# Layer 1's expert down products as three fp16 products, with layer 1's engine programs in a new order

### What is the reference?

```python
def _L1_ffn_ref(x, router_W, router_b, sW1, sb1, sW2, sb2, eW1, eb1, eW2, eb2):
    ...
    shared = jax.nn.relu(xt @ sW1 + sb1) @ sW2 + sb2
    probs = jax.nn.softmax(xt @ router_W + router_b, axis=-1)
    top_p, top_i = jax.lax.top_k(probs, K)            # K = 3
    cw = jnp.zeros((n, E)).at[jnp.arange(n)[:, None], top_i].set(top_p)
    h = jax.nn.relu(jnp.einsum('nd,edh->neh', xt, eW1) + eb1)
    ye = jnp.einsum('neh,ehd->ned', h, eW2) + eb2
    routed = jnp.einsum('ned,ne->nd', ye, cw)
    return shared + routed
```

### Which lines change?

The down weight is split in halves along with the up weight, in one instruction over 256 columns on each engine, and the ring of split weights goes from four to three, freed by the down product. `hid` is rounded to fp16 by ScalarE (`hh`), and GpSimd makes its low half (`hl`); the down product is three fp16 matmuls for each token tile. The programs of all four engines in layer 1 have a new order; layer 0's are as they were.

```diff
@@ -100,7 +100,7 @@
             ("n1_stats", [P, NT, 6], F32), ("n1_mv", [P, NT, 2], F32), ("n1_var", [P, NT], F32),
             ("n1_power", [P, NT], F32), ("n1_rstd", [P, NT], F32), ("g1_rwh", [P, E1], F16),
             ("g1_rwl", [P, E1], F16), ("g1_row", [P, NO, wide], F32), ("cw1", [P, NO, NE1], F32),
-            ("a1_mx", [P, 2, NO, P], F16), ("e1_wh", [P, 4, C], F16), ("e1_wl", [P, 4, C], F16))}
+            ("a1_mx", [P, 2, NO, P], F16), ("e1_wh", [P, 3, 2, C], F16), ("e1_wl", [P, 3, 2, C], F16))}
 
     def sb(self, name, shape, dt=F32):
         return self.tiles[name]
...
@@ -1683,19 +1683,21 @@
 
     inner, out = bank[:, 5, 0:OWN], bank[:, 7, 0:OWN].rearrange("p (t c) -> p t c", t=NO)
     hid = m.sb("e1_hid", [P, 2, OWN])
-    wh = kept.sb("e1_wh", [P, 4, C], F16)
-    wl = kept.sb("e1_wl", [P, 4, C], F16)
-    s = m.sems("e1", "w_high w_low a_ready hid_done down_done accumulated")
+    hh = m.sb("e1_hh", [P, 2, OWN], F16)
+    hl = m.sb("e1_hl", [P, 2, OWN], F16)
+    wh = kept.sb("e1_wh", [P, 3, 2, C], F16)
+    wl = kept.sb("e1_wl", [P, 3, 2, C], F16)
+    s = m.sems("e1", "w_high w_low a_ready hid_done hid_high hid_low down_done accumulated")
 
     def scalar_split(act, e, w_loaded):
         w_loaded(act, e)
-        if e >= 4:
-            act.wait_ge(s["a_ready"], e - 3)
-        nc.scalar.activation(wh[:, e % 4], w["e1"][:, e, 0], ACT.Copy).then_inc(s["w_high"], 1)
+        if e >= 3:
+            act.wait_ge(s["down_done"], e - 2)
+        nc.scalar.activation(wh[:, e % 3], w["e1"][:, e], ACT.Copy).then_inc(s["w_high"], 1)
 
     def gpsimd_split(pool, e):
         pool.wait_ge(s["w_high"], e + 1)
-        nc.gpsimd.tensor_tensor(wl[:, e % 4], w["e1"][:, e, 0], wh[:, e % 4], ALU.subtract
+        nc.gpsimd.tensor_tensor(wl[:, e % 3], w["e1"][:, e], wh[:, e % 3], ALU.subtract
                                 ).then_inc(s["w_low"], 1)
 
     def tensor_up(pe, e):
@@ -1703,26 +1705,41 @@
         free(pe, min(e // 2 + 2, H // 2))
         if e >= 1:
             pe.wait_ge(s["hid_done"], e)
-        three_passes(nc, inner, wh[:, e % 4, :], wl[:, e % 4, :], xq["h"][:], xq["l"][:]
+        three_passes(nc, inner, wh[:, e % 3, 0], wl[:, e % 3, 0], xq["h"][:], xq["l"][:]
                      ).then_inc(s["a_ready"], 1)
 
     def scalar_relu(act, e):
         act.wait_ge(s["a_ready"], e + 1)
         if e >= 2:
-            act.wait_ge(s["down_done"], e - 1)
+            act.wait_ge(s["hid_low"], e - 1)
         nc.scalar.activation(hid[:, e % 2, :], inner, ACT.Relu, bias=w["e1_b"][:, e:e + 1]
                              ).then_inc(s["hid_done"], 1)
 
+    def scalar_hidden_high(act, e):
+        act.wait_ge(s["hid_done"], e + 1)
+        if e >= 2:
+            act.wait_ge(s["down_done"], e - 1)
+        nc.scalar.activation(hh[:, e % 2], hid[:, e % 2], ACT.Copy).then_inc(s["hid_high"], 1)
+
+    def gpsimd_hidden_low(pool, e):
+        pool.wait_ge(s["hid_high"], e + 1)
+        if e >= 2:
+            pool.wait_ge(s["down_done"], e - 1)
+        nc.gpsimd.tensor_tensor(hl[:, e % 2], hid[:, e % 2], hh[:, e % 2], ALU.subtract
+                                ).then_inc(s["hid_low"], 1)
+
     def tensor_down(pe, e):
-        pe.wait_ge(s["hid_done"], e + 1)
+        pe.wait_ge(s["hid_low"], e + 1)
         if e == 0:
             pe.wait_ge(route["acc_ready"], 1)
         else:
             pe.wait_ge(s["accumulated"], e)
         for t in range(NO):
             cols = slice(t * P, (t + 1) * P)
-            ins = nc.tensor.matmul(out[:, t, :], hid[:, e % 2, cols], w["e1"][:, e, 1],
-                                   start=True, stop=True)
+            nc.tensor.matmul(out[:, t, :], hh[:, e % 2, cols], wh[:, e % 3, 1], start=True, stop=False)
+            nc.tensor.matmul(out[:, t, :], hh[:, e % 2, cols], wl[:, e % 3, 1], start=False, stop=False)
+            ins = nc.tensor.matmul(out[:, t, :], hl[:, e % 2, cols], wh[:, e % 3, 1],
+                                   start=False, stop=True)
         ins.then_inc(s["down_done"], 1)
 
     def vector_accumulate(dve, e):
@@ -1738,7 +1755,8 @@
         ins.then_inc(s["accumulated"], 1)
 
     return {"scalar_split": scalar_split, "gpsimd_split": gpsimd_split, "tensor_up": tensor_up,
-            "scalar_relu": scalar_relu, "tensor_down": tensor_down,
+            "scalar_relu": scalar_relu, "scalar_hidden_high": scalar_hidden_high,
+            "gpsimd_hidden_low": gpsimd_hidden_low, "tensor_down": tensor_down,
             "vector_accumulate": vector_accumulate, "accumulated": s["accumulated"],
             "hid_done": s["hid_done"]}
 
```

The beginning of PE's program, and of ScalarE's and GpSimd's; the rest is reordered in the same manner, VectorE's too:

```diff
@@ -1909,127 +1927,127 @@
             att["tensor_key"](pe, 0)
             att["tensor_query"](pe, 0)
             att["tensor_scores"](pe, 0, 0)
+            tensor_logits(pe)
             att["tensor_values"](pe, 0)
-            tensor_logits(pe)
+            att["tensor_scores"](pe, 0, 1)
             att["tensor_query"](pe, 1)
-            att["tensor_scores"](pe, 0, 1)
             att["tensor_key"](pe, 1)
             att["tensor_row"](pe, 0)
             moe["tensor_up"](pe, 0)
             att["tensor_scores"](pe, 1, 0)
             att["tensor_transposed"](pe, 0, 0)
+            att["tensor_values"](pe, 1)
             moe["tensor_up"](pe, 1)
-            att["tensor_values"](pe, 1)
             att["tensor_scores"](pe, 1, 1)
             att["tensor_transposed"](pe, 0, 1)
+            att["tensor_query"](pe, 2)
             route["tensor_turn"](pe)
-            att["tensor_query"](pe, 2)
             att["tensor_key"](pe, 2)
             att["tensor_row"](pe, 1)
             route["tensor_bias"](pe)
             att["tensor_scores"](pe, 2, 0)
             att["tensor_transposed"](pe, 1, 0)
+            moe["tensor_down"](pe, 0)
             att["tensor_values"](pe, 2)
+            att["tensor_scores"](pe, 2, 1)
+            att["tensor_transposed"](pe, 1, 1)
             moe["tensor_up"](pe, 2)
-            moe["tensor_down"](pe, 0)
...
             scalar_x(act, 0)
             scalar_x(act, 1)
-            moe["scalar_split"](act, 0, loaded["e1"])
-            moe["scalar_split"](act, 1, loaded["e1"])
-            moe["scalar_split"](act, 2, loaded["e1"])
             scalar_own_x(act)
             att["scalar_key"](act, 0)
             att["scalar_query"](act, 0)
             att["scalar_values"](act, 0)
+            moe["scalar_split"](act, 0, loaded["e1"])
+            moe["scalar_split"](act, 1, loaded["e1"])
+            moe["scalar_split"](act, 2, loaded["e1"])
             att["scalar_query"](act, 1)
             att["scalar_key"](act, 1)
-            moe["scalar_split"](act, 3, loaded["e1"])
             route["scalar_exp"](act)
             moe["scalar_relu"](act, 0)
             att["scalar_exp"](act, 0, 0)
             att["scalar_values"](act, 1)
             moe["scalar_relu"](act, 1)
+            moe["scalar_hidden_high"](act, 0)
             att["scalar_exp"](act, 0, 1)
+            att["scalar_query"](act, 2)
             route["scalar_turn"](act)
-            att["scalar_query"](act, 2)
             att["scalar_key"](act, 2)
+            moe["scalar_hidden_high"](act, 1)
             att["scalar_high"](act, 0, 0)
             att["scalar_high"](act, 0, 1)
             att["scalar_exp"](act, 1, 0)
             att["scalar_values"](act, 2)
             att["scalar_high"](act, 1, 0)
+            moe["scalar_relu"](act, 2)
+            moe["scalar_split"](act, 3, loaded["e1"])
+            att["scalar_key"](act, 3)
+            att["scalar_exp"](act, 1, 1)
+            moe["scalar_relu"](act, 3)
+            moe["scalar_hidden_high"](act, 2)
+            att["scalar_query"](act, 3)
+            moe["scalar_hidden_high"](act, 3)
+            att["scalar_values"](act, 3)
             moe["scalar_split"](act, 4, loaded["e1"])
...
         def _(pool):
+            att["gpsimd_zeros"](pool)
+            route["gpsimd_high"](pool)
+            route["gpsimd_low"](pool)
             norm["gpsimd_constant"](pool)
-            route["gpsimd_preset"](pool)
             norm["gpsimd"](pool, 0)
             norm["gpsimd"](pool, 1)
+            att["gpsimd_v_ones"](pool)
+            route["gpsimd_preset"](pool)
             moe["gpsimd_split"](pool, 0)
             moe["gpsimd_split"](pool, 1)
-            route["gpsimd_high"](pool)
             moe["gpsimd_split"](pool, 2)
-            route["gpsimd_low"](pool)
-            att["gpsimd_zeros"](pool)
-            att["gpsimd_v_ones"](pool)
-            moe["gpsimd_split"](pool, 3)
+            moe["gpsimd_hidden_low"](pool, 0)
+            moe["gpsimd_hidden_low"](pool, 1)
             att["gpsimd_low"](pool, 0, 0)
             att["gpsimd_low"](pool, 0, 1)
+            moe["gpsimd_split"](pool, 3)
+            att["gpsimd_low"](pool, 1, 0)
+            moe["gpsimd_hidden_low"](pool, 2)
+            moe["gpsimd_hidden_low"](pool, 3)
             moe["gpsimd_split"](pool, 4)
-            att["gpsimd_low"](pool, 1, 0)
+            att["gpsimd_low"](pool, 1, 1)
```

(151 more changed lines are left out.)

93 lines of the change are left out of this document (35 added, 58 removed).

### What does the profiler show before the change?

One profiled execution on the slowest core, in us unless ns is written; L12 is line 12 of the kernel. 1 busy time (PEld: TensorE's weight loads), 2 busy tenths in 40 slices (PEclk: granted clock), 3 DMA queues, 4 the chain that ended last, 5 costly groups with the idle time before them and its releaser, 6 DMA issues.

```text
span 181.9 us, 4810 instructions; the slowest of 8 cores (178.9 to 181.9 us)
## 1 busy us (share of the span) xinstructions
PE 166.0 (91%) x1825; PEld 108.4 (60%) x1825; DVE 138.2 (76%) x362; ACT 120.5 (66%) x215; POOL 115.0 (63%) x137
## 2 busy tenths in 40 slices
PE   7789879988898979999989978999999999999993
PEld 2236325553462636463676635688796878788892
DVE  0657999988988897855758679868868968793474
ACT  2247793847877984669733244986898769898921
POOL 8662298987795895678952350096437484479830
PEclk9978999999999999999999999999999999999999
DMA  4993200303961950010059000000000000000001
GB/s 134 249 298 125 63 29 19 96 11 89 264 189 42 134 158 0 0 34 29 0 124 382 16 2 4 0 0 4 2 4 0 4 4 0 4 0 4 4 4 32
DMA packets 8855, 11.61 MB, mean 64 GB/s; under 512 B 584, under 2 KB 7016, under 8 KB 8448
## 3 DMA queue, kind: packets, MB, share of 16 engines
q1 hardware_dynamic: 8688, 11.02, 21.8%
q10 hardware_dynamic: 144, 0.28, 0.5%
HBM read 11.13 MB, written 0.16 MB: 62 GB/s over the span
## 4 chain that ended last, share of the span: by engine, by line
PE 59%; DVE 14%; POOL 12%; issue 7%; ACT 4%; DMA 3%; DVEq 0%; POOLq 0%; ACTq 0%
PE bank L1584 8%; PE bank L111 6%; PE bank L743 5%; PE bank L114 5%; PE bank L112 5%; POOL e_up L712 4%; PE bank L1724 4%; PE bank L1589 3%; DVE a_top L511 3%; PE bank L121 3%; DMA x<-in_x 3%; PE bank L1536 2%; POOL e_up L706 2%; DVE a_sums L1550 2%; DVE e_hid L728 2%
## 5 line engine op out<-in xcount | busy, mean ns | idle before, releaser
L1608 POOL TENSOR_TENSOR a_pl<-a_p,a_ph 128x1024 f16<-128x1024 f32 x16 | 33.9, 2136 | 20.8 <-ACT a_ph L1604 20.8
L561 ACT ACTIVATE a_pt<-bank 128x1024 f32<-128x1024 f32 (+2 forms) x24 | 21.2, 884 | 10.1 <-PE bank L548 10.0
L511 DVE TENSOR_REDUCE a_top<-bank 128x2 f16<-128x384 f32 (+2 forms) x24 | 19.1, 824 | 2.9 <-PE bank L478 2.7
L1550 DVE CUSTOM_DVE_ANT_1 a_sums<-bank,han 128x512 f16<-128x512 f32 x32 | 20.7, 684 | 0.5 <-PE bank L1536 0.3
L712 POOL TENSOR_TENSOR e_up<-e_up,e_gate 128x512 f32<-128x512 f32 x15 | 19.5, 1303 | 2.4 <-DVE e_gate L685 1.7
L1598 ACT ACTIVATE a_p<-bank 128x1024 f32<-128x1024 f32 x16 | 16.4, 1024 | 4.4 <-PE bank L1589 3.7
L743 PE MATMUL bank<-w_down,e_hid 128*128 128x128 f32 x128 | 16.2, 280 | 1.4 <-DVE e_hid L728 1.4
L743 PEld LDWEIGHTS bank<-w_down,e_hid 128*128 128x128 f32 x128 | 15.0, 191 | 2.5 <-DVE e_hid L728 1.8
L1604 ACT ACTIVATE a_ph<-a_p 128x1024 f16<-128x1024 f32 x16 | 16.4, 1052 | 0.1
L706 POOL TENSOR_SCALAR e_up<-e_up 128x512 f32<-128x512 f32 x16 | 11.5, 717 | 7.4 <-ACT e_up L694 6.5
L728 DVE SCALAR_TENSOR_TENSOR e_hid<-e_th,e_up 128x512 f32<-128x512 f32 x16 | 13.9, 882 | 1.9 <-POOL e_up L712 1.2
(11 more groups left out here) (251 smaller groups left out, 517.6 us busy)
## 6 DMA issues: line engine op xcount, KB each, us to landing
w_gu<-in_gu SPq DMA_DIRECT2D x8, 256.0 KB, 4.2
w_late<-in_late SPq DMA_DIRECT2D x16, 128.0 KB, 3.5
w_e<-in_e SPq DMA_DIRECT2D x2, 1024.0 KB, 8.8
han<-rb_scratch SPq DMA_DIRECT2D x1, 1536.0 KB, 10.2
w_down<-in_down SPq DMA_DIRECT2D x1, 1024.0 KB, 10.4
han<-rb_scratch SPq DMA_DIRECT2D x1, 1024.0 KB, 8.2
more<-in_more SPq DMA_DIRECT2D x1, 553.0 KB, 6.5
first<-in_first ACTq DMA_DIRECT2D x1, 269.5 KB, 5.1
```

Source lines behind the costliest of these rows:

```text
L511: ins = nc.vector.reduce_max(top[:, g % 2, i, 64 * pair:64 * pair + 64:32], smax[:, :, at:at + SEEN[i]], AXX)
L561: nc.scalar.activation(pt[:, c % 3, 2 * pair:2 * pair + 2, 0:w], st[:, :, 0:w], ACT.Exp, scale=scale).then_inc(s["exp_done"], 1)
L1550: ins = nc.vector.tensor_tensor_reduce(sums[:, a].rearrange("p (b n) -> p b n", b=2), smax[:, a].rearrange("p (b n) -> p b n", b=2), bias_ ...
L1608: nc.gpsimd.tensor_tensor(pl[:, p % 2, u], p32[:, p % 2, u], ph[:, p % 2, u], ALU.subtract).then_inc(s["lo_ready"], 1)
```

### How long did it take before?

| stretch, us | PE | DVE | ACT | POOL | PE clock |
|---|---|---|---|---|---|
| whole span, 181.9 | 166.0 (91%) | 138.2 (76%) | 120.5 (66%) | 115.0 (63%) | |
| 100 to 110 | 8.52 | 7.48 | 3.53 | 4.04 | 1.00 |
| 110 to 120 | 9.50 | 9.20 | 7.33 | 2.00 | 1.00 |
| 120 to 130 | 9.95 | 7.99 | 8.04 | 6.38 | 1.00 |
| 130 to 140 | 10.00 | 7.24 | 8.19 | 6.71 | 1.00 |
| 140 to 150 | 10.00 | 8.02 | 7.27 | 5.85 | 1.00 |
| 150 to 160 | 10.00 | 7.67 | 9.14 | 4.22 | 1.00 |
| 160 to 170 | 10.00 | 6.43 | 8.70 | 9.87 | 1.00 |
| 170 to 182 | 8.78 | 6.52 | 4.29 | 3.91 | 1.00 |

### What was expected?

PE was taken to set the pace in layer 1 (busy 49.95 of 50 us), with ScalarE second. The sum was 182.7 - 1.9 - 0.9 + 1.5 = 181.4 us, range 178.6 to 185.0.

### Faster or slower?

Run time went down by 0.74%.

Over 22 runs of each kernel the change takes 182.17 us at the median (180.67 to 199.89), the kernel before 183.42 (181.83 to 187.57). The ratio is 0.9926, with a 95% interval of 0.9902 to 0.9951: about 1.35 us, or 0.7%, faster, with 0.9 to 1.8 us inside the interval. In some executions of either kernel the cores of one die show a lower clock and the time is some per cent longer, as the 199.89 us is; the ratios leave these out.

A forecast was written before the change was run, and what follows sets the result against it.

The forecast's parts named there:

- PE's cheaper down products: Layer 1's experts: six fp16 matmuls replace four fp32 records on PE, counted 0.12 us for each expert, 1.9 us saved.
- a shorter entry of layer 1: Layer 1's start: GpSimd's presets go ahead of its splits, ScalarE's first three splits behind its first projections; 0.9 us saved.
- new waits of PE: Layer 1's down product waits for relu, rounding and subtraction on ScalarE and GpSimd, which also carry the softmax; 1.5 us charged.
- The strongest way to the slower side: Layer 1: ScalarE sets the pace, exponentials come late, PE idles between experts, 185 us; slower by over 1% had 0.21.

### Why the forecast came out, though its terms did not

The forecast was 182.7 less 1.9 (PE's cheaper down products) less 0.9 (a shorter entry of layer 1) plus 1.5 (new waits of PE), or 181.4 us, 0.7% faster; measured was 0.7% faster (182.17 us against 183.42, ratio 0.9926). It had given more to a gain over 1% (0.42) than to one within 1% (0.37), where the result lies. The size is right by luck, as the errors cancelled. The 1.5 us of waits was not there; against that, 0.8 of the entry's 0.9 us was not there either, and the sum left out a price of 1.0 us for the new order.

Layer 1's times below are those of core 0's trace, from PE's first transposition of the layer's normalised input to the end: 78.85 us before, 77.70 after.

**The main cause: PE's time for the down products.** PE is busy 10.00 of each 10 us from 130 to 170 us before, and from start to next start a down product in fp32 holds it for 0.50 us where six fp16 matmuls hold it for 0.34. The forecast counted 0.12 us for each expert, 1.9 in all. With the fp32 products put back in the new kernel, and all else left, layer 1 grew from 77.70 to 79.83 us: 2.1 us, or 0.13 for each expert. This step held. The Trainium skill ("FP8 and Floating Point Precision", TensorE Precision Notes) says that true FP32 takes four passes through the array. Four passes against three at 0.056 us each would make 0.45 against 0.34 us for two token tiles, an estimate. The trace agrees for the shortest of the sixteen fp32 down products before, 0.45 us; the others take up to 0.57, and 0.51 in the mean, against 0.34 for fourteen of the sixteen after.

**The step that failed: 1.5 us for PE's new waits on ScalarE and GpSimd.** It was not measured but charged on ScalarE's load, 47.8 us of work in a stretch of 48.5. The load came as forecast: a rounding takes 0.416 us, a split 0.415, and ScalarE was busy 9.28 to 9.64 us of each 10. The waits did not. The new order with the old arithmetic took 79.78 us in layer 1, and with the fp32 down products and all the added work 79.83: 21 us more work on the two engines for 0.05 us, which is as far as the ends can be read. With the added work left out of the new kernel, the stretch from the first exponential to the last moved by 0.07 us only. In this order, an engine that is 95% busy costs PE next to nothing, as its results come before they are wanted. The strongest way to the slower side, ScalarE setting the pace at 185 us, was the same reading of the same number.

**What the sum left out: the order has a price.** The forecast took the reordering as free. With the arithmetic of before, the new order took 0.93 us more in layer 1 (79.78 against 78.85) for the same 1097 matmuls. PE's starts, set against the usual distance for each kind of matmul, account for about 0.87 of it, an estimate: scores that wait for VectorE's low half of a key (0.27), PE standing before the last softmax product, for GpSimd's last subtraction (0.18), and before the last down product, for VectorE to free the bank (0.23), and two more changes between matmuls of 64 and of 128 rows, at 0.10 us each (0.19). Of the 0.93 us, 0.71 shows as busy time of PE, as a matmul's record outlasts its turn by up to 0.2 us and covers such a loss. The Trainium skill ("Perfetto Trace Analysis", Identifying the Most-Contended Engine) says that the busy share of matmuls is a poor measure of how close PE is to its limit. This trace agrees: 10.00 of 10 us busy before and after hid differences of this size.

The old order was no way around this price in the two placings that I tried. The new arithmetic in the old order made the kernel 8.8% slower, and 6.7% with the splits as early as the buffers let them; layer 1 took 93.96 and 89.92 us on core 0, a part of it as a lower granted clock. PE stood for up to 2.8 us ahead of one product, because GpSimd had the weight's low half queued behind two softmax subtractions of 2.1 us each.

**The entry: 0.9 us counted, 0.07 there.** The forecast took the presets and splits that GpSimd does at layer 1's start off the chain and counted 0.9 us. The first maximum came 0.3 us sooner (3.75 us after the first transposition, where it was 4.03), but the first exponential only 0.07 (10.13 against 10.20): what lies between grew by 0.2 us in the new order. With the splits put ahead of the presets and of the first projections again in the new kernel, layer 1 grew by 0.89 us, as the splits are wider now (0.62 to 0.65 us each on GpSimd's chain). So the move keeps the wider splits from costing 0.9 us; it does not gain that against the kernel before.

The sum in measured terms, for layer 1: the order with its entry +0.93, the added work on ScalarE and GpSimd +0.05, PE's cheaper products -2.13, together -1.15 us. Forecast were -1.9, -0.9 and +1.5, together -1.3.

### What carries over to other kernels?

Where PE sets the pace, price a product by the distance from its start to the next matmul's start; here three fp16 passes (0.34 us) beat an fp32 product (0.45 to 0.57 us), as the halves are made on other engines. Do not charge the bounding engine for another engine's load: ask of each new result whether it is ready when its turn comes, and place it in the order so that it is; here the same work cost 0.05 us in one order, and in another layer 1 took 11 to 15 us more. Price a new order by itself, with the old arithmetic in it, before crediting the arithmetic, and look for its losses in PE's starts, as its busy time hides them.

### What did the runs show of the hardware?

A GpSimd memset can hold up a VectorE operation that shares no data with it. With three fp16 memsets running on GpSimd, two fp32 normalisations of 128x128 on VectorE took 1.63 us together, up to 1.56 for one, where they take 0.60 together without them; it moved all of layer 1 by 0.64 us. The Trainium skill ("SBUF — State Buffer", Who interferes with whom) says that VectorE and GpSimd share a pair of ports as an exclusive lock: a tensor_scalar on VectorE, as these normalisations are, can run in a mode that needs the pair, and then the one that comes second waits for the whole instruction. The trace agrees in kind; which mode VectorE ran in, it does not show.

Changing between matmuls of 64 and of 128 rows costs PE about 0.10 us, in either direction, an estimate from PE's starts: of the 30 such changes behind the entry in the kernel before, 29 lost 0.08 to 0.11 us against the usual distance between starts.

A pause of PE can be paid twice. With the first splits ahead of the presets again in the new kernel, PE stood for 1.37 to 1.39 us near layer 1's entry on all eight cores. On core 2 it had been busy 1.28 and 0.94 us of the two stretches of 2 us up to the pause's end, and in the next two the granted clock was 0.60 and 0.54, that is near the lower of its two levels, 1.2 GHz. Layer 1 took 79.42 us there, and 78.59 on core 0, which kept its clock; three of the eight cores lost it and five did not, so the pause alone does not decide. The kernel after, whose pause there is 0.60 us, showed no such fall in layer 1 on any core.
